# Routing and experts in one stage, with a work list handed out in three parts

### What is the reference?

```python
x = x + gnn(layernorm(x), conv_weights, attn_l, attn_r, h_bias, src, dst, edge_type)
t = layernorm(x)
# the expert layer
logits = t @ Wr + br                                  # [3750, 8]
top_p, top_idx = top_k(softmax(logits), 2)
weights = top_p / top_p.sum(-1)
xn = layernorm(t)
xe = xn[None] * ln_g[:, None] + ln_b[:, None]         # per expert
h = gelu(xe @ W1 + b1)                                # 256 -> 1024
y = h @ W2 + b2                                       # 1024 -> 256
x = x + (weights[..., None] * y[top_idx]).sum(1)
```

### Which lines change?

The two stages become one. The routing takes three batches of 6, 10 and 14 tiles. After the first batch five steps of one unit are handed out from the counts so far (regions that are sure to be full), after the second five steps of two units, and the remaining 51 units (18 steps of two, 15 of one) after the last: 43 steps in place of 40. The last batch's turns and logits stand between the first expert steps in each engine's order, and its 28 scatters between the first adds to `out`. The turns read the rows before they are normalised (the mean is folded into the router's weights, the scale is applied to the logits), one scatter row pair is normalised in one instruction, and GpSimd divides the last batch's sums. The hidden values, the expert's rows and the results lie in the space of `acc`. The steps are written out one after another; the loop of six steps is gone. A cut of the diff:

```diff
--- before.py
+++ after.py
 assert LBP * LBJ == EBLOCKS
 
 SLOT_TILE = 256
+BATCHES_R = ((0, 6), (6, 16), (16, TILES))
+EARLY1, EARLY2 = 5, 5
 UNITS = (2 * N_NODES + EXPERTS * (P - 1)) // P
-N_BIG = (-(-2 * N_NODES // P) - EXPERTS + 1) // 2
-N_SMALL = UNITS - 2 * N_BIG
-HALVES_OF = [2, 2, 1] * (N_BIG // 2) + [1] * (N_SMALL - N_BIG // 2)
+LEFT = UNITS - EARLY1 - 2 * EARLY2
+N_BIG = -((EARLY1 + 2 * EARLY2 + EXPERTS - -(-2 * N_NODES // P)) // 2)
+N_SMALL = LEFT - 2 * N_BIG
+HALVES_OF = [1] * EARLY1 + [2] * EARLY2 + [2, 1] * 12 + [2, 2, 1] * 3
 STEPS_E = len(HALVES_OF)
-assert (-(-2 * N_NODES // P) - EXPERTS) % 2 == 1 and N_BIG % 2 == 0 and sum(HALVES_OF) == UNITS and HALVES_OF.count(2) == N_BIG
+FIRST2, FIRST3 = EARLY1, EARLY1 + EARLY2
+assert HALVES_OF[FIRST3:].count(2) == N_BIG and HALVES_OF[FIRST3:].count(1) == N_SMALL
+assert 2 * P * BATCHES_R[0][1] - EXPERTS * (P - 1) > (EARLY1 - 1) * P
...
-def route_stage(nc, sb, xb, wr, br, slots_x, experts1, experts2, b2, out):
+def route_expert_stage(nc, sb, xb, wr, br, experts1, experts2, b2, slots_x, out):
...
+        sums = acc[:].rearrange("p t w -> p (t w)")
+        AT_X = 2 * KH * SLOT_TILE
+        AT_Y = AT_X + 2 * KD * SLOT_TILE
+        hT = sums[:, 0:AT_X].rearrange("p (q m c) -> p q m c", q=2, m=KH)
+        xeT = sums[:, AT_X:AT_Y].rearrange("p (q k c) -> p q k c", q=2, k=KD)
+        yrow = sums[:, AT_Y:AT_Y + 2 * HALVES * D].rearrange("p (q j d) -> p q j d", q=2, j=HALVES)
...
+        ROUTING = 4
+        psT = psX
+        psL = psY[:, 1, 0:D]
+        psC = psY[:, 1, D:2 * D]
...
+                sp.dma_start(xs[:, batch(0)], x_tiles[:, batch(0)]).then_inc(x_in[0], 16)
+                sp.dma_start(wr_sb[:], wr.rearrange("(k p) e -> p k e", p=P)).then_inc(small_in, 16)
+                sp.dma_start(br_all[:], br.to_broadcast([P, E])).then_inc(small_in, 16)
+                for b in range(1, NB):
+                    sp.dma_start(xs[:, batch(b)], x_tiles[:, batch(b)]).then_inc(x_in[b], 16)
+                store(0)
+                sp.wait_ge(table_ready, 1)
+                for n in range(W_BUFS):
+                    e = expert(n)
+                    load_w1(n, e)
+                    load_w2(n, e)
+                store(1)
+                sp.wait_ge(scattered[0], 32 * SIZE[0])
+                load_rows(0)
+                load_rows(1)
+                sp.wait_ge(xT_ready, 1)
+                sp.wait_ge(tail_kept, 1)
+                load_rows(2)
+                store(2)
+                sp.dma_start(out[ROWS:ROWS + P], xs[:, 0]).then_inc(out_stored[2], 16)
+                for n in range(N - W_BUFS):
+                    later = n + W_BUFS
+                    if later == FIRST2:
+                        sp.wait_ge(table_ready, 2)
+                        sp.wait_ge(scattered[1], 32 * SIZE[1])
+                    if later == FIRST3:
+                        sp.wait_ge(pads_known, 1)
+                        for e in range(E):
+                            at = sp.value_load(pad_at[0:1, e:e + 1], min_val=0, max_val=E * REGION - P)
+                            sp.dma_start(slots_x[bass.ds(at, P), :], slots_x[PAD_ROW:PAD_ROW + P]).then_inc(pads_in, 16)
+                        sp.wait_ge(table_ready, 3)
+                        sp.wait_ge(scattered[2], 32 * SIZE[2])
+                        sp.wait_ge(pads_in, 16 * E)
+                    sp.wait_ge(xT_ready, n + 2)
+                    sp.wait_ge(tail_kept, n + 2)
+                    load_rows(later)
+                    e = expert(later)
+                    sp.wait_ge(h_used, n * KH + KH)
+                    load_w1(later, e)
+                    sp.wait_ge(y_copied, halves_before[n + 1])
+                    load_w2(later, e)
...
+                def add(n):
+                    if n == 0:
+                        pool.wait_ge(out_stored[0], 16)
+                    if n == FIRST2:
+                        pool.wait_ge(out_stored[1], 16)
+                    if n == FIRST3:
+                        pool.wait_ge(out_stored[2], 32)
+                    if n > 0:
+                        pool.wait_ge(y_added[1 - n % 2], added_before[1 - n % 2][n] * 16)
+                    for j in range(HALVES_OF[n]):
+                        wait_apart(pool, y_scaled, halves_before[n] + j + 1, carrier)
+                        pool.indirect_dma_start(out, bass.IndirectOffsetOnAxis(ap=node[:, n % RING, j], axis=0), yrow[:, n % 2, j], None,
+                                                compute_op=ALU.add).then_inc(y_added[n % 2], 16)
+
+                pool.wait_ge(rden_ready, 1)
+                for n in range(*BATCHES_R[2]):
+                    part = acc[:, n, 0:D].rearrange("p (h d) -> p h d", h=HEADS)
+                    ins = pool.tensor_tensor(part, part, rden[:, n].unsqueeze(2).to_broadcast([P, HEADS, HD]), ALU.mult)
+                ins.then_inc(divided, 1)
+                for n in range(BATCHES_R[1][1]):
+                    scatter(n)
+                for n in range(3):
+                    add(n)
+                lo, hi = BATCHES_R[2]
+                for n in range(lo, hi):
+                    scatter(n)
+                    if n == lo + 3:
+                        add(3)
+                    if n == lo + 7:
+                        add(4)
+                for n in range(FIRST2, N):
+                    add(n)
+                for q in range(2):
+                    pool.wait_ge(y_added[q], added_before[q][N] * 16)
...
+                    pe.wait_ge(xs_ready, batch_of(2 * p) + 1)
+                    free = p - 1 if p < BATCHES_R[2][0] // 2 else p
+                    if free > 0:
+                        pe.wait_ge(turn_copied, free)
+                    for i in range(2):
+                        for k in range(KD):
+                            ins = pe.transpose(psT[:, pair_bank(p), (i * KD + k) * P:(i * KD + k + 1) * P],
+                                               xs[:, 2 * p + i, k * P:(k + 1) * P], ident)
+                    ins.then_inc(turned_sem, 1)
+
+                def pair_logits(p):
+                    b = batch_of(2 * p)
+                    pe.wait_ge(turn_copied, p + 1)
+                    if 2 * p == BATCHES_R[b][0]:
+                        pe.wait_ge(counts_read, b)
+                    for i in range(2):
+                        at = (2 * p + i - BATCHES_R[b][0]) * E
+                        for k in range(KD):
+                            ins = pe.matmul(psL[:, at:at + E], xtT[:, p % 2, i, k], wr_even[:, k], start=k == 0, stop=k == KD - 1)
+                    if 2 * p + 2 == BATCHES_R[b][1]:
+                        ins.then_inc(logits_ready, 1)
...
+                pe.wait_ge(even_ready, 1)
+                for b in range(2):
+                    lo, hi = BATCHES_R[b]
+                    for p in range(lo // 2, hi // 2):
+                        turn_pair(p)
+                        if p > lo // 2:
+                            pair_logits(p - 1)
+                    pair_logits(hi // 2 - 1)
+                    counts(b)
+
+                front, back = range(KH // 2), range(KH // 2, KH)
+                first, last = BATCHES_R[2][0] // 2, BATCHES_R[2][1] // 2 - 1
+
+                def next_pair(p):
+                    pair_logits(p)
+                    if p < last:
+                        turn_pair(p + 1)
+
+                assert last - first == 6
+                turn_pair(first)
+                turn(0)
+                next_pair(first)
+                first_layer(0)
+                turn(1)
+                next_pair(first + 1)
+                first_layer(1, front)
+                next_pair(first + 2)
+                first_layer(1, back)
+                next_pair(first + 3)
+                turn(2)
+                second_layer(0, front)
+                next_pair(first + 4)
+                second_layer(0, back)
+                next_pair(first + 5)
+                first_layer(2, front)
+                next_pair(first + 6)
+                first_layer(2, back)
+                turn(3)
+                second_layer(1)
+                for n in range(2, N):
+                    if n + 1 < N:
+                        first_layer(n + 1)
+                    if n + 2 < N:
+                        turn(n + 2)
+                    second_layer(n)
+                    if n == 2:
+                        counts(2)
...
+                def normalise(b, i):
+
+                    if i == 0:
+                        act.wait_ge(norm_ready, b + 1)
+                    n = BATCHES_R[b][0] + i
+                    act.activation(xn[:, n, :, 0:D], xs[:, n].unsqueeze(1).to_broadcast([P, 2, D]), ACT.Identity,
+                                   bias=off[:, b, i:i + 1], scale=scl[:, b, 1, i:i + 1]).then_inc(xn_ready, 1)
...
+                front, back = range(KH // 2), range(KH // 2, KH)
+                first = BATCHES_R[2][0] // 2
+                copy_pair(first)
+                copy_pair(first + 1)
+                deviation(2)
+                gelu(0)
```

(275 more changed lines are left out.)

532 lines of the change are left out of this document (149 added, 383 removed).

### What did one profiled run look like?

One profiled execution on the slowest core, in us unless ns is written; L12 is line 12 of the kernel. 1 busy time (PEld: TensorE's weight loads), 2 busy tenths in 40 slices (PEclk: granted clock), 3 DMA queues, 4 the chain that ended last, 5 costly groups with the idle time before them and its releaser, 6 DMA issues. The chain is left out here.

```text
span 2157.7 us, 38665 instructions
## 1 busy us (share of the span) xinstructions
PE 1839.1 (85%) x9042; PEld 1550.4 (72%) x9043; DVE 1140.8 (53%) x3072; ACT 850.6 (39%) x2220; POOL 1144.4 (53%) x1157
## 2 busy tenths in 40 slices
PE   8999778988888888888888788888561999999998
PEld 6888666766767666767767667676351888888887
DVE  6323145667667676677677677767773121212121
ACT  2222444544444444444445444543083222222222
POOL 4000377777777777777777777776055122222222
PEclk9999766788888888888888888878755999999999
DMA  6453344444444444444444444443244777777774
GB/s 243 174 197 150 131 111 110 112 113 110 113 112 109 112 112 111 113 110 110 113 110 111 113 111 111 113 106 89 69 149 144 240 225 235 212 229 217 235 213 130
DMA packets 119910, 308.99 MB, mean 143 GB/s; under 512 B 26919, under 2 KB 70823, under 8 KB 105668
## 3 DMA queue, kind: packets, MB, share of 16 engines
q0 software_dynamic: 60192, 149.24, 26.9%
q1 hardware_dynamic: 59556, 158.18, 21.2%
HBM read 250.66 MB, written 57.71 MB: 143 GB/s over the span
## 5 line engine op out<-in xcount | busy, mean ns | idle before, releaser
L746 POOL DMA_INDIRECT gath<-feats,idxT x996 | 952.1, 956 | 488.9 <-issue 291.7
L1044 PE MATMUL psP<-gath,hot 128*128 128x260 f32 x1992 | 619.6, 465 | 54.7 <-DVE gath L855 54.1
L1044 PEld LDWEIGHTS psP<-gath,hot 128*128 128x128 f32 x1992 | 437.6, 231 | 139.5 <-issue 51.3
L1031 PEld LDWEIGHTS psE<-er,hotT 128*128 128x128 f32 x1992 | 292.7, 226 | 123.6 <-issue 122.8
L1031 PE MATMUL psE<-er,hotT 128*128 x1992 | 307.0, 303 | 81.1 <-ACT hotT L967 43.6
L967 ACT COPY hotT<-psOT 128x512 f32<-128x512 f32 x249 | 144.9, 582 | 450.6 <-PE psOT L1015 450.5
L957 ACT ACTIVATE hot<-cst,ndlT 128x128 f32<-128x128 f32 x996 | 317.4, 393 | 4.7 <-PEq L312 4.7
L864 DVE TENSOR_TENSOR acc<-acc,psP 128x260 f32 x498 | 210.5, 423 | 196.6 <-issue 75.5
L1566 POOL DMA_INDIRECT out<-yrow,node x66 | 102.6, 1554 | 392.1 <-DVE yrow L1681 290.6
L855 DVE TENSOR_TENSOR gath<-gath,psA 128x1024 f32<-128x1024 f32 x249 | 301.1, 1220 | 9.9 <-ACT gath L987 2.5
L1636 ACT ACTIVATE hT<-psH,w1buf 128x256 f32<-128x256 f32 (+1 forms) x320 | 119.1, 434 | 352.1 <-PE psH L1596 352.1
(11 more groups left out here) (226 smaller groups left out, 1185.3 us busy)
## 6 DMA issues: line engine op xcount, KB each, us to landing
w1buf<-in_experts SPq DMA_DIRECT2D x40, 1030.0 KB, 7.8
w2buf<-in_experts SPq DMA_DIRECT2D x40, 1024.0 KB, 5.6
feats<-frow SPq DMA_DIRECT2D x29, 1040.0 KB, 3.9
gath<-feats,idxT POOLq DMA_INDIRECT x996
meta<-in_edges SPq DMA_DIRECT2D x464, 12.0 KB
xrow<-slots_x SPq DMA_DIRECT2D x26, 258.0 KB, 6.5
b_all<-in_b SPq DMA_DIRECT2D x40, 128.0 KB, 6.5
xs<-xb SPq DMA_DIRECT2D x5, 768.0 KB, 9.4
```

Of the source, the lines that this page charges most:

```text
L746: pool.indirect_dma_start(gath[:, r, u], None, feats, bass.IndirectOffsetOnAxis(ap=idxT[:, r, u:u + 1], axis=0)).then_inc(gath_in[r], 16)
L1031: ins = pe.matmul(psE[:, u * W % 512:u * W % 512 + W], hotT[:, j % 2, k * P:(k + 1) * P], tables[k // BLK], start=True, stop=True)
L1044: ins = pe.matmul(psP[:, bank(g, b, r), 0:FW], hot[:, r, u], gath[:, r, u], start=u % BLK == 0, stop=u % BLK == BLK - 1)
```

### How long did it take before?

| what | value |
|---|---|
| median of 3 runs | 2160.04 us (2158.41 to 2162.55) |
| profiled execution, its span | 2157.7 us |
| PE / DVE / ACT / POOL busy over the span | 85% / 53% / 39% / 53% |
| stage of routing, first to last instruction | 1550.5 to 1657.3 us |
| PE in the routing: turns L1244, logits L1249 (30 tiles) | 19.2 us, 26.6 us |
| PE waits from 1640 us to the end | 33.2 us, 2 times, for `xrow<-slots_x` |
| weights of one step: `w1buf`, `w2buf`, `b_all` | 1030.0, 1024.0, 128.0 KB |
| from 1650 us on, all queues | 108.27 MB, mean 213 GB/s |
| 1900 to 2000 us | PE busy 100.00 us, clock 1.00, DMA share 0.74, 226 GB/s |

### What did the forecast say?

The prediction took the kernel to be bound by stage order, expert matmuls waiting behind routing's scatters. It summed 65 - 11 - 10 - 2 = 42 us gained, so 2118 us, with a range of 2098 to 2142 us.

### Faster or slower?

Change in run time: -1.5%.

The changed kernel takes 2124.96 us, the median of 4 runs (2123.26 to 2128.4), beside 2159.86 us for the kernel before in the same comparison (2158.41 to 2162.55): a ratio of 0.9845, with a 95% interval of 0.9834 to 0.9857, so 34.9 us less. The forecast was 2118 us, in a range of 2098 to 2142 us. The profiled execution has a span of 2126.6 us.

The account below looks back on a forecast made before the run.

Parts of the forecast that it names:

- taking TensorE's expert work out from behind GpSimd's 60 scatters: Between routing and experts: the first expert matmul, at 1675.3 us before, starts 65 us earlier.
- no second stall would follow: Between the early expert steps: the forecast named no wait for later scatters and gave it no size.
- The step that missed at the start: First expert layer: twelve scatters through at about 1593 us; VectorE and TensorE with the second batch hold it until 1610.
- 11 for the last batch's turns and logits on TensorE: Between expert steps: the last 14 tiles, at 1.5 us a tile at clock 0.50, cost about 11 us at full clock.
- 10 for weights and hand-outs: Five one-unit steps: weights take 8.5 us each on shared queues; with hand-outs on VectorE, 10 us lost.
- 2 for smaller steps: Expert steps: three more steps and six more first layers at 128 columns cost 1 to 2 us.
- The rival: Ten early steps: clock stays at 0.50, costing 110 us, about 2225 us; held unlikely, 0.06 for any slower end.
- The straight code in place of the loop: Expert steps written out: named a smaller risk of the same kind as the clock, without a size.
- A gain of 42 us: Whole kernel: 65 us won at the start less 11, 10 and 2 given back, so about 2118 us.

### Why was the prediction right, and which of its steps missed?

**The main cause: expert steps run while the rest is routed.** The forecast said that the gain comes from taking TensorE's expert work out from behind GpSimd's 60 scatters. It does. The kernel fell from 2159.86 to 2124.96 us, and with every step held back until all was routed, in the same merged stage with the same shorter routing, it took 2164.36 us, a ratio of 1.0012 to the kernel before, where the early steps make it 0.9845. There the first expert matmul stood 125.3 us after the start of routing, as before the change (124.8 us); with the early steps it stands at 66.6 us. The 58.1 us between are the gain, and 23.0 us of it are given back before the end.

**Five steps do not suffice.** The forecast took it for granted that no second stall would follow. That rests on the second helping: with the five one-unit steps alone the kernel took 2162.63 us, because TensorE then waited 40.2 us in one piece for the rows of step 5 (steps count from 0, so it is the first behind the five). The last 28 scatters start at 1663.4 us there, behind the third add on GpSimd and once VectorE has their slots, and need 1.27 us each, 36 us; the ten units of the second helping are what TensorE works meanwhile. So the change pays as a whole, and half of it would have been worth nothing.

**The step that missed at the start.** The forecast had the first twelve scatters through at about 1593 us, 42.5 us after routing's start, and therefore took VectorE and TensorE with the second batch for what holds back the first expert matmul: 1610 us, 59.5 us after routing's start. Both engines were done in time (VectorE had the second batch's slots 56.7 us after routing's start), but the rows came last. The first scatter left 4.0 us later than in the kernel before, counted from routing's start; two of the first ten held GpSimd for 3.0 and 4.6 us; and so the last of the twelve left it at 1606.0 us, 51.5 us after routing's start. Then it took 7.5 us until it had landed and the rows could be asked for, with a transfer share of 1.01 from the weights of three steps (6.5 MB) and a store. TensorE waited 7.1 us, as much as lies between 59.5 and 66.6 us. With two of the three sets of weights and the store asked for after the rows, the landing took 2.6 us and the first expert matmul came at 61.2 us. The time did not fall (2128.95 us), because the next rows then queued behind the late weights for 6.4 us. The page "DMA: Bandwidth & Descriptors" of the Trainium skill (SWDGE vs HWDGE vs iDMA) says that the DMA engines are shared by transfers from GpSimd and from the other queues and that each engine takes turns between them; the landing of 7.5 us beside the weights, and of 2.6 us with most of them put behind, agrees with the sharing; no run here shows the turns.

**What was given back: the sum right, its terms not.** The forecast gave back 23 us: 11 for the last batch's turns and logits on TensorE, 10 for weights and hand-outs, 2 for smaller steps. 23.0 us were given back, but not so. Behind the first expert matmul the turns, logits and counts take 8.0 us, as a part was already done. No wait of TensorE was for weights, although a one-unit step works 7.3 us and its 2.18 MB take 8.5 us at 258 GB/s. Three sets were loaded ahead, the turns and logits lay between the steps, and only five such steps follow each other; that this is the reason is argued from the order of the work, no run tried it. In the place of that wait stand 5.1 us for VectorE, busy with the last table of steps, a wait of 1.8 us for a copy, and about 5.2 us in which matmuls ran longer than in a steady step (5.6, 3.3 and 8.6 us where 3.6, 1.8 and 6.9 are usual). The kernel before lost 1.0 us in the same way at its start, so 4.2 us of these are new. Another 1.8 us stand behind the last matmul: 11.9 us to the end, where it was 10.1. The merged stage without early steps has about 11.5 us there, so most of this belongs to the merged stage and not to the early steps; its cause was not tried. That sums to 20.9 us; the other 2.1 us are spread over the 38 steps behind, about what the forecast took for three more and narrower steps. Writing the table one step later took away the 5.1 us wait and brought 2120.38 us. That a term too large and terms left out cancelled is luck.

**The rival.** The forecast's way to end slower was a clock that stays at 0.50 through the ten early steps, at 2225 us. The granted clock was 0.50 from 1570 to 1620 us, 0.73 in the ten us after it and 1.00 from 1630 on, with 0.83 in two later stretches of ten us, each with a wait in it. The page "TensorE: Matmul & The Clock Gate" of the Trainium skill (What's actually happening) says that "the default state is throttled, and activity releases the throttle"; the trace agrees in the direction, and here the matmuls at a lower clock cost 5 us, not 110. The straight code in place of the loop cost nothing that shows between the steps: TensorE is busy 100.00 of 100 us from 1800 to 2100 us in both kernels.

**Size.** A gain of 42 us was forecast and 35 measured. The 7 us between are lost at the start, where TensorE waited 7.1 us for rows; but with that wait taken away the start moved by 5.4 us and the time by nothing, so they are not to be had by that alone.

### What carries over to other kernels?

Where a slow dispatcher (here indirect transfers at 1.27 us each) stands between two stages and the second is bound by another engine, hand out the part of the second stage that partial counts already make certain, and check that each helping lasts until the next is ready: too small a helping moves the same stall and gains nothing. Price the small transfers that open the overlap beside the bulk loads issued just before them, and keep long chains of tiny instructions behind the one result that the bottleneck engine waits for. Before taking a merge for the cause, run the merged stage without the overlap.

### What did the runs show of the hardware that was not expected?

- A row load of 129 KB could take 2.0 us from issue to landing, and up to 18.6 us behind 4.4 MB of weights and a store; a wait can so be moved by the order of issues without being shortened.
- Scatters on GpSimd leave every 1.27 us, but two of the first ten hold it for 3.0 and 4.6 us, the fourth and the tenth. In the run without early steps, where no weights were on the queues then, they were the first and the seventh, with the same lengths, so the weights are not the cause; in the kernel before, the longest of the 60 is 2.1 us. The runs do not tell what the cause is.
- A wait costs more than its length, and not the same each time. After the wait of 5.1 us the next 32 matmuls took 8.6 us in place of 6.9; in the run with rows ahead of weights they took 10.0 us after a wait just as long. Without that wait the stretch from routing to the end was 4.7 us shorter, and not 6.4, as matmuls behind another, unchanged wait took 1.7 us more.
